# Two FFN blocks taken from the first half of the batches, started before the routing is complete

## What was changed

Expert 0's list now starts with two blocks (`LEAD`) that hold only picks from batches 0 to 3. Should expert 0 have fewer than 256 picks there, `hole_bf` shifts all later ranks of that expert by the missing number, and the free slots stay with filler rows (rows 0 to 127 of the scratch, which were rows T to T+127). The inversion of the first two sets already gives these 256 tokens; POOL gathers them between its marks of batches 4 and 5. PE, ACT and DVE get blocks 0 and 1 written out, with ranks, inversions and tables of the last batches between their parts, and the loop begins with block 2. The matmuls of `stay_warm` and the early load of the Silu table are gone; the first splits of expert 1's weights have fixed places.

```diff
+LEAD = 2
-NBLK = (2 * T + E * (P - 1)) // P
+NBLK = (2 * T + LEAD * P + E * (P - 1)) // P
-PAIRS = (FULL - 1) // 2
+PAIRS = (FULL - LEAD) // 2
...
 POOL, attention:
                     for b in SETS[ENDS[t - 2]]:
                         mark_places(b, PICKS)
+                        if b == 4:
+                            gather_lead()
...
+            def gather_lead():
+                pool.wait_ge(lead_ready, 1)
+                pool.wait_ge(rows_filler, 16)
+                pool.wait_ge(lead_rows_out, 16 * (LEAD_SET + 1))
+                for s in range(LEAD):
+                    gather(s, s % 2, token_lead[:, s:s + 1], ready=S * (SETS[LEAD_SET][-1] + 1))
...
 ACT:
+                if t == B:
+                    stage(0, 0)
+                    x_high(0, 0)
...
-            second_odds(NS - 1)
-            nc.scalar.activation(first_silu[:, :], ones[:, 0:1], ACT.Silu)
-            stage(0, 0)
-            x_high(0, 0)
             stage(1, 1)
+            second_odds(NS - 1)
+            gate(0, 0)
+            x_high(1, 1)
+            gate(0, 1)
+            h_high(0, 0)
+            split_high(1, 0)
+            gate(1, 0)
+            h_high(0, 1)
+            stage(2, 0)
+            x_high(2, 0)
+            stage(3, 1)
+            split_high(1, 1)
+            gate(1, 1)
+            h_high(1, 0)
+            split_high(1, 2)
             act.wait_ge(tables_ready, 1)
-            step(0, 0, first=True)
...
 PE, ranks(g):
+                if g == LEAD_SET:
+                    pe.wait_ge(chosen_ready, g + 1)
+                    for t in range(z):
+                        nc.tensor.matmul(count_ps, ones_bf[:, :], chosen[:, t, :], start=(t == 0), stop=(t == z - 1))
                 nc.tensor.matmul(out, ones_bf[:, :], base_bf[:, :, :].broadcast_to([P, wide, E]), start=True, stop=False)
+                if g > LEAD_SET:
+                    nc.tensor.matmul(out, ones_bf[:, :], hole_bf[:, :, :].broadcast_to([P, wide, E]), start=False, stop=False)
...
 PE, behind attention:
-            pe.wait_ge(x2_ready, B)
-            late = SETS[NS - 3][0]
-            for b in SETS[NS - 3]:
-                invert(b, late, B - 1)
-            ranks(NS - 1)
-            invert(B - 2, late, B - 1)
-            invert(B - 1, late, B - 1)
...
             pe.wait_ge(pT_copied, TB * B)
-            stay_warm(4)
             transpose_x(0)
+            expand(0, 0, 0, e)
+            pe.wait_ge(x2_ready, B)
+            for b in SETS[NS - 3]:
+                invert(b, late, B - 1)
+            ranks(NS - 1)
+            pe.wait_ge(ends_read, 1)
+            expand(0, 0, 1, e)
+            transpose_x(1)
+            invert(B - 2, late, B - 1)
+            invert(B - 1, late, B - 1)
+            transpose_h(0, 0)
+            expand(1, 1, 0, e)
+            transpose_h(0, 1)
+            pe.wait_ge(token_at_ready, 1)
+            contract(0, 0, e)
+            transpose_x(2)
+            expand(1, 1, 1, e)
+            transpose_h(1, 0)
+            contract(0, 1, e)
             pe.wait_ge(experts_ready, 1)
-            step(0, 0, first=True)
             with pe.Fori(0, PAIRS) as i:
-                step(i * 2 + 1, 1)
-                step(i * 2 + 2, 0)
+                step(i * 2 + LEAD, 0)
+                step(i * 2 + (LEAD + 1), 1)
...
 DVE:
+            def leave_hole():
+                link(V.tensor_scalar(hole[0:1, :], count_ps[0:1, 0:1], -1.0, float(LEAD * P), ALU.mult, ALU.add))
+                V.tensor_scalar(hole_bf[0:1, 0, 0:1], hole[0:1, :], 0.0, None, ALU.max).then_inc(hole_ready, 1)
...
                         add_places(ENDS[t - 4])
+                        if ENDS[t - 4] == LEAD_SET:
+                            V.scalar_tensor_tensor(out=token_lead[:, :], in0=from_begin[:, 0:LEAD], scalar=c("filler"),
+                                                   in1=from_begin[:, 1:LEAD + 1], op0=ALU.add, op1=ALU.subtract)\
+                             .then_inc(lead_ready, 1)
```

More of the change, by code:

```diff
@@ L69 @@
 NS = len(SETS)
+LEAD_SET = 1
+assert E * (P - 1) + LEAD * P < CAP and FULL % 2 == 0 and LEAD == 2
 OT_AT = TB * OW
@@ L158, in build_program @@
         before_bf = sb("before_bf", [P, P], BF16)
+        hole_bf = sb("hole_bf", [P, 1, E], BF16)
+        hole = sb("hole", [P, 1])
+        token_lead = sb("token_lead", [P, LEAD], I32)
+        lead_expert = sb("lead_expert", [P, 1], I32)
         ones_bf = sb("ones_bf", [P, P], BF16)
@@ L267, in build_program @@
             sem(n) for n in ("bases_ready", "experts_ready", "tables_ready", "all_landed"))
+        hole_ready, lead_ready, lead_rows_out, ends_read, lead_expert_set = (
+            sem(n) for n in ("hole_ready", "lead_ready", "lead_rows_out", "ends_read", "lead_expert_set"))
         loads_ended = sem("loads_ended")
@@ L279, in build_program, with x_bank @@
         block = ctx.enter_context(nc.Block())
+        def x_bank(s):
+            return bank[4] if isinstance(s, int) and s == 0 else bank[7]
         def gu_part(where, part, col, n):
@@ L340, in _ @@
             load_x(sp, 7)
[L341 to L344, removed]
+            sp.dma_start(out_d[0:P, :], x_d[T:T + P, 0:D]).then_inc(zero_out, 16)
+            sp.dma_start(rows_d[0:P, :], x_d[T:T + P, :]).then_inc(rows_filler, 16)
+            out_v = out_d[P:P + T, :].rearrange("(t p) d -> p t d", p=P)
+            rows_v = rows_d[P:P + T, :].rearrange("(t p) d -> p t d", p=P)
             def store_rows(g):
@@ L453, in mark_places, with column, keep_index, gather @@
                 ins.then_inc(hits_ready, 1)
+            def column(s):
+                return pool.value_load(tab[0:1, 4, bass.ds(s, 1)], min_val=0, max_val=SLOTS - 1)
+            def keep_index(into, s, i):
+                nc.gpsimd.tensor_copy(into[:, i:i + 1], token_at[:, bass.ds(column(s), 1)]).then_inc(index_kept, 1)
+            def gather(s, q, index, ready=T):
+                if not isinstance(s, int) or s >= 2:
+                    pool.wait_ge(x_staged, s - 1)
+                    pool.wait_ge(weights_kept, s - 1)
+                pool.sem_inc(index_settled, 1)
+                nc.gpsimd.indirect_dma_start(out=xg[:, q, :], out_offset=None, in_=rows_d[0:P + ready, :],
+                                             in_offset=bass.IndirectOffsetOnAxis(ap=index, axis=0))                  .then_inc(x_loaded[q], 16)
+            def gather_lead():
[4 more added lines that the diff above has]
+                    gather(s, s % 2, token_lead[:, s:s + 1], ready=S * (SETS[LEAD_SET][-1] + 1))
             score_scale(0, 1)
@@ L477, in _ @@
             mark_places(B - 1, BY_POOL)
[L479 to L493, removed]
             def scatter(n, r, index):
@@ L514, in end_pieces, with step @@
                             split_low((v >> 3) + 1, p)
-            def step(s, r):
-                middle_piece(s)
-                pool.wait_ge(index_kept, s * 2 + 4)
+            nc.gpsimd.tensor_copy(index_out[:, 0:1], token_lead[:, 0:1]).then_inc(index_kept, 1)
+            pool.wait_ge(token_at_ready, 1)
+            pool.wait_ge(rows_out, 16 * (NS - 1 - LEAD_SET))
+            pool.wait_ge(bases_ready, 1)
+            for s in range(LEAD, RING):
+                keep_index(index_in, s, s)
+            pool.wait_ge(index_kept, 3)
+            for s in range(LEAD, RING):
+                gather(s, s % 2, index_in[:, s:s + 1])
+            split_low(1, 0)
+            keep_index(index_in, RING, 0)
+            pool.wait_ge(index_kept, 4)
+            gather(RING, 0, index_in[:, 0:1])
+            keep_index(index_in, RING + 1, 1)
+            pool.wait_ge(zero_out, 16)
+            pool.wait_ge(out_init, 16 * B)
+            def step(s, r, lead=False):
+                if lead:
+                    split_low(1, 1)
+                else:
+                    middle_piece(s)
+                pool.wait_ge(index_kept, s * 2 + 3)
                 here, ahead = (r + 1) % RING, (r + 2) % RING
@@ L523, in step @@
                 keep_index(index_in, s + 5, ahead)
-                end_pieces(s)
+                if lead:
+                    split_low(1, 2)
+                else:
+                    end_pieces(s)
                 pool.wait_ge(y_added, 16 * s)
                 pool.sem_inc(y_free, 1)
[L528 to L549, removed]
-            SURE = (FULL - 1) // RING
-            with pool.Fori(0, SURE) as i:
+            SURE = (FULL - 1) // RING
+            for u in range(RING):
+                step(u + 1, u, lead=(u + 1 < LEAD))
+                if u + 1 < LEAD:
+                    pool.wait_ge(tables_ready, 1)
+            with pool.Fori(1, SURE) as i:
                 for u in range(RING):
@@ L566, in _ @@
                 steps_while_used(i * RING + 1, 0, RING)
-            steps_while_used(ROUNDS * RING + 1, 0, NBLK - 1 - ROUNDS * RING)
+            if NBLK - 1 > ROUNDS * RING:
+                steps_while_used(ROUNDS * RING + 1, 0, NBLK - 1 - ROUNDS * RING)
```

(138 more changed lines are left out.)

57 lines of the change are left out of this document (12 added, 45 removed).

## The program it belongs to

```python
x = x + tanh(g_xattn) * xattn(layernorm(x), ctx_1024, Wq, Wk, Wv, Wo)   # 8 batches x 256 tokens x 256
h = layernorm(x)                                                       # T = 2048 tokens
probs = softmax(h @ gate_w.T)                                          # 8 experts
w, idx = top_k(probs, 2);  w = w / sum(w)
combine = zeros(T, 8).at[arange(T)[:, None], idx].add(w)
for e in range(8):                                                     # I = 1024
    g, u = split(h @ gate_up[e].T, 2)
    out += combine[:, e, None] * (silu(g) * u @ down[e].T)
x = x + tanh(g_ffn) * out
```

## Where the time went without the edit

| what | before |
|---|---|
| median of 3 runs | 457.43 us (456.93 to 459.66) |
| time of the profiled execution | 462.26 us |
| its span | 460.5 us |
| PE busy | 425.9 us (92%) |
| DVE, ACT, POOL busy | 216.1, 199.9, 262.7 us |
| blocks run (scatters) | 34 |
| granted PE clock, 100 to 110 us and 110 to 114 us | 0.50 |
| granted PE clock, 114 to 118 us | 0.63 |
| granted PE clock, 118 to 150 us | 1.00 |

### Profiler output for the unedited kernel

One profiled execution on the slowest core, in us unless ns is written; L12 is line 12 of the kernel. 1 busy time (PEld: TensorE's weight loads), 2 busy tenths in 40 slices (PEclk: granted clock), 3 DMA queues, 4 the chain that ended last, 5 costly groups with the idle time before them and its releaser, 6 DMA issues.

```text
span 460.5 us, 10836 instructions
## 1 busy us (share of the span) xinstructions
PE 425.9 (92%) x2486; PEld 353.0 (77%) x2487; DVE 216.1 (47%) x571; ACT 199.9 (43%) x389; POOL 262.7 (57%) x264
## 2 busy tenths in 40 slices
PE   7989999777899999999999999999999999999950
PEld 6555666554588889888888888888888988888840
DVE  2553768767634434444343434434344433534330
ACT  1466754411364326435624633373337336433310
POOL 3118376696359525954972993299327954963221
PEclk9997988865999999999999999999999999999996
DMA  8950021922124421632461353125411551112211
GB/s 277 400 222 24 24 70 35 329 99 70 47 78 144 121 40 23 205 115 37 136 194 23 108 166 93 23 71 175 120 23 32 197 136 25 23 25 32 42 26 11
DMA packets 19564, 46.54 MB, mean 101 GB/s; under 512 B 2365, under 2 KB 13701, under 8 KB 16453
## 3 DMA queue, kind: packets, MB, share of 16 engines
q1 hardware_dynamic: 11632, 35.20, 22.2%
q0 software_dynamic: 6720, 9.64, 11.4%
q10 hardware_dynamic: 1188, 1.44, 0.9%
HBM read 37.54 MB, written 9.00 MB: 101 GB/s over the span
## 4 chain that ended last, share of the span: by engine, by line
PE 82%; DVE 6%; DMA 3%; ACT 2%; issue 2%; POOL 1%; POOLq 1%; SPq 0%; DVEq 0%; ACTq 0%
PE att L975 20%; PE sc L955 20%; PE misc L955 10%; PE qbank L955 10%; PE pT L965 6%; PE sc L792 2%; PE att L831 2%; DMA x<-in_x 2%; PE misc L808 2%; PE att L939 2%; PE misc L816 2%; PE qbank L781 1%; PE sc L774 1%; PE att L756 1%; PE pT L800 1%
## 5 line engine op out<-in xcount | busy, mean ns | idle before, releaser
L499 POOL DMA_INDIRECT out<-xT_all,index_out x34 | 54.5, 1604 | 109.2 <-DVE xT_all L1348 100.8
L975 PE MATMUL att<-dn,hT 128*128 x816 | 113.9, 288 | 1.5 <-DVE hT L1326 1.4
L975 PEld LDWEIGHTS att<-dn,hT 128*128 128x128 f32 x816 | 101.3, 189 | 2.0 <-issue 1.9
L955 PE MATMUL sc<-gu,xT 128*128 x408 | 101.9, 398 | 0.0
L955 PEld LDWEIGHTS sc<-gu,xT 128*128 128x128 f32 x408 | 74.1, 188 | 14.2
L955 PE MATMUL misc<-gu,xT 128*128 x204 | 80.0, 392 | 1.6 <-ACT xT L678 0.8
L955 PE MATMUL qbank<-gu,xT 128*128 x204 | 79.9, 392 | 0.0
L385 POOL TENSOR_TENSOR gu<-wraw,gu 128x2048 f32 x14 | 64.5, 4618 | 9.7 <-ACT gu L595 7.5
L1322 DVE TENSOR_TENSOR xT_all<-xT_all,sc 128x512 f32<-128x512 f32 x34 | 23.4, 689 | 87.2 <-ACT xT_all L685 87.2
L685 ACT ACTIVATE xT_all<-misc 128x512 f32<-128x512 f32 x34 | 20.3, 598 | 75.1 <-PE qbank L955 71.8
L1322 DVE TENSOR_TENSOR xT_all<-xT_all,qbank 128x512 f32<-128x512 f32 x34 | 23.4, 688 | 58.0 <-ACT xT_all L685 58.0
(11 more groups left out here) (157 smaller groups left out, 515.4 us busy)
## 6 DMA issues: line engine op xcount, KB each, us to landing
wraw<-in_gu SPq DMA_DIRECT2D x16, 1024.0 KB, 5.3
wraw<-in_dn SPq DMA_DIRECT2D x8, 1024.0 KB, 5.2
x<-in_x SPq DMA_DIRECT2D x8, 266.0 KB, 11.9
xT_all<-in_xT SPq DMA_DIRECT2D x4, 512.0 KB, 12.0
out<-x SPq DMA_DIRECT2D x8, 256.0 KB, 2.2
rows_scratch<-x SPq DMA_DIRECT2D x3, 532.0 KB, 3.7
xT_all<-rows_scratch,index_in POOLq DMA_INDIRECT x37, 2.9
out<-xT_all,index_out POOLq DMA_INDIRECT x34, 3.9
```

What stands on the lines that cost most here:

```text
L499: nc.gpsimd.indirect_dma_start(out=out_d, out_offset=bass.IndirectOffsetOnAxis(ap=index, axis=0), in_=y[:, r, :], in_offset=None, compute_ ...
L955: mm = nc.tensor.matmul(bank[2 * hf + n][:, :], xT[:, par, xp, k, :], gu_part(where, wp, k * 2 * I + col, HALF), start=(k == 0 and xp == 0 ...
L975: mm = nc.tensor.matmul(bank[6][:, 0:D], hT[:, hf, hp, j * P:(j + 1) * P], dn_part(where, wp, (hf * JH + j) * D, D), start=(hf == 0 and j ...
```

## On the chip

The edit cost 1.9% of the run time.

| what | before | after |
|---|---|---|
| median of 10 runs | 458.27 us (456.82 to 460.16) | 466.8 us (464.94 to 469.44) |
| ratio | | 1.0192, 95% interval 1.016 to 1.0224 |
| time of the profiled execution | 462.26 us | 463.83 us |
| its span | 460.5 us | 462.0 us |
| blocks run (scatters) | 34 | 34 |

The kernel became 1.9% slower, about 8.8 us. The hole stayed without consequence: 34 blocks ran, as before.

A forecast was written before the change was run, and what follows sets the result against it. One chain from attention through ranks, tables and first gather was taken as the bound, then TensorE. Block 2 moving from 136.2 to 129.7 us gains 6.5 us, minus about 0.5 us: 6 us, so 451.4 us, range 447.5 to 456.5.

The forecast's parts named there:

- Block 0 starts near 103.2 us: Start of the FFN: first gathers land near 100 us, so block 0 can start near 103.2 us instead of 118.86 us.
- The hole opens no further block: Expert 0's first half reaches 256 picks, so the hole stays empty; an extra block would cost 9.7 us.
- The list gets 3 to 6 us later: Index tables come 3 to 6 us later, behind block 0's first half and two gathers; block 2's gather at 120 to 123 us.
- Then 8.6 us from that gather to block 2: Landing to split takes 4 us, the rest of blocks 0 and 1 4.6 us; block 2 at 128 to 131.5 us.
- About 0.5 us for ScalarE and VectorE work in the way: Deduction of about 0.5 us from the 6.5 us gained at block 2, leaving 6 us.
- An extra block as the strongest way to be slower, 461 us: Expert 0 short in batches 0 to 3, hole opens a 35th block, about 461 us; slower by over 1%: 0.06.
- TensorE's own work would let block 2 start at 125 to 127 us: Before block 2 TensorE owes 19 us plus 2 to 4 us for half clock; alone, 125 to 127 us against 136.19 us.

## Looking back

### Why the prediction was wrong

The prediction was 451.4 us (447.5 to 456.5), 6 us faster than before; the kernel took 466.8 us, 1.9% slower (ratio 1.0192, 1.016 to 1.0224).

The main cause is that the change made GpSimd's splits of expert 1's weights overlap VectorE's table chain, the 13 small operations that work out which pieces of weights are split beside which block. An operation of the chain with two operands in SBUF, and a copy in SBUF, that fell beside such a split lasted until GpSimd's 4.6 us operation ended: a multiplication of 0.54 us took 5.40 us and a copy of 128x8 numbers 1.93 us. The chain took 11.5 us instead of 4.9 us, and TensorE stood 4.54 us in block 2. With the two splits moved behind the tables, the kernel took 460.15 us: of the 1.92% of loss 1.47% went. A collision with one GpSimd operation of 3.6 us, made in the kernel before, cost 3.5 us (ratio 1.0076, 1.0048 to 1.0104), and the same operation without the collision nothing (1.0006, 0.9976 to 1.0036).

This agrees with the Trainium skill, "SBUF — State Buffer", section "SBUF: two separate sides": VectorE and GpSimd share one pair of ports, held for a whole instruction, against VectorE's operations in a two-port mode or, where GpSimd's operation reads SBUF, with two inputs in SBUF, and the loser fully blocks. The rows of this case show both kinds held (the multiplication with two inputs for 5.40 us, the copy for 1.93 us), and a reduction with one input not held (0.89 us beside GpSimd's subtract).

Point by point. Times "from attention's end" are counted from the start of the last attention matmuls, 100.27 us before and 94.63 us after; that difference is luck of the granted clock in attention.

- **Block 0 starts near 103.2 us.** It started 4.0 us after the start of the last attention matmuls; forecast were about 3. Right. The early rows were there in time.
- **The hole opens no further block.** Right: 34 blocks.
- **The list gets 3 to 6 us later.** A little too small. From attention's end VectorE wrote the list 18.1 us on instead of 11.9 us, and the gather of block 2 began after 23.6 us, where 19.7 to 22.7 was forecast. Most of it, 5 us, is that the last ranks stood behind block 0's first expansion, which took 5.3 us at half clock (98.66 to 103.94 us); VectorE's share of the FFN work between rank and list added 1.1 us, and GpSimd's gather followed the table of the blocks' first slots by 3.0 us instead of 2.2 us. The two early gathers, which the forecast put ahead of the last marks, held nothing up: GpSimd was idle for 0.86 us before it began those marks.
- **Then 8.6 us from that gather to block 2.** It took 9.8 us, since TensorE had been idle and expanded block 1's second half partly at half clock (4.17 us instead of 3.0 us). Together these two steps leave a gain of 2.5 us at block 2 instead of 6.5 us. With idle matmuls in this gap, and the two splits behind the tables, the clock stayed at 1.00 and that expansion took 3.01 us, instead of 5.23 us with the splits behind the tables alone.
- **About 0.5 us for ScalarE and VectorE work in the way.** This is the step that failed, and it turned the sign. In its place the runs showed 8.1 us: the 4.54 us wait for block 1's last product behind the tables, 1.1 us for the PSUM bank that the same engine had to empty, and the rest at a lower clock (a contraction of 2.92 us instead of 1.7 us, transposes of 1.12 us instead of 0.60 us, an expansion of 3.49 us instead of 3.0 us). The prediction counted block 2's start as the end of the stage, and GpSimd's splits stood in none of its terms. It asked nothing about the tables, which before ran beside block 0's first expansion, with no split on GpSimd, and now run beside the splits and hold up block 2. The order alone did not do it: with block 1's last product ahead of the chain and the collision left, the kernel took 468.76 us, and with that product behind the chain and the collision gone TensorE did not wait for it.
- **An extra block as the strongest way to be slower, 461 us.** The wrong danger was named. It was also priced a little high, at 9.7 us; a block in the loop takes 9.45 us.
- **TensorE's own work would let block 2 start at 125 to 127 us.** The terms given add up to 124.4 to 126.4 us; the later list decided, so this changed nothing.

What is left when the collision is gone is a kernel 0.45% slower than before (0.15% to 0.76%), about 2 us, although block 0 starts 12.7 us earlier from attention's end in its profile. The late list takes that head start away: the rows of block 2 decide, and block 2 starts at 35.6 us from attention's end, against 35.9 us before. About 1.0 us more goes in the loop: in all five profiles with the change TensorE takes 284.9 to 285.0 us from the start of block 3 to that of the last block, in all three without it 283.9 us; the reason is open. The end of the kernel, from the start of the last block on, took 30.9 to 31.3 us in four of those five and 33.0 us in the one with only the splits moved, against 30.6 to 30.8 us; a run with one empty round fewer did not separate this from scatter. An earlier block 2 alone is not a gain either: with idle matmuls it started 32.4 us from attention's end, against 35.9 us before, and the kernel took 458.15 us, the time of before (ratio 1.0013, 0.9973 to 1.0054).

### What to carry to other kernels

Moving work to run beside other work is priced by what both engines touch, not only by who waits for whom: before a GpSimd elementwise operation of several us is placed beside VectorE, list the VectorE operations in that stretch, and count on it that one which reads two operands from SBUF, or copies or casts there, lasts until GpSimd ends. A long duration of one line in a trace, for a shape that takes a tenth of it elsewhere, is the sign of this wait if it ends with GpSimd's operation, as 5.40 us beside 0.54 us did here; it is counted as busy time and appears in no list of waits.

A head start is worth only what it moves at the first point that depends on all the data. Follow the sum past that point by one whole steady period, over every engine's fixed order, before the gain is booked.

### What the runs showed of the hardware that was not expected

- A VectorE copy of 128x8 numbers lasted 3.68 us, and a cast of 128x44 from fp32 to int32 2.99 us, each until GpSimd's subtract ended; in these rows the size of VectorE's operation did not matter, only what was left of GpSimd's. Without overlap they took 0.16 and 0.19 us. An operation with one operand in PSUM was not held: the low part of xT, at 122.98 us in the middle of GpSimd's first split, took its usual 0.43 us.
- The early attention stage of the same order of work ended 5.6 us apart in two profiled executions (94.63 and 100.27 us), with a granted clock of 1.00 in one and 0.74 in the other from 40 to 50 us, though TensorE had been busy for 17.45 of the 20 us before that in both. A comparison of spans alone would have put the change at 1.5 us instead of 8.8 us.
